# Inverse softmax sums written wide by the vector engine, second query loads issued by the sync engine, narrow exponential blocks copied by the scalar engine

## What was changed

The vector engine's reciprocal now reads the six row sums of a chunk broadcast over 32 columns and writes `linv_wide` itself, in two instructions (192 and 64 columns); GpSimd's two copies and the narrow tile `linv` are gone. The second-wave query loads move from GpSimd's queue to the sync engine's, between the key loads of the second and the third wave. Every block copy that begins at key block 0 is now the scalar engine's; before, heads 1 and 4 of chunks 0 to 3 were the vector engine's (8 copies per image). The wait of `attended` for the output bias is split in two, and GpSimd's weight splitting in the last image waits for the wide reciprocals.

```diff
@@ class Passage
-                        eng = "dve" if k0 or (not wide_unit(n) and h % 3 == 1) else "act"
+                        eng = "dve" if k0 else "act"
@@ sync engine
                     for r, part in enumerate((QKh, QKh, QKl)):
                         load_keys(sp, 1, j, r, part)
+                for j in range(2):
+                    for r, part in enumerate((QKh, QKl, QKh)):
+                        load_queries(sp, 1, j, r, part)
                 sp.wait_ge(qk_lo, NQ * (i + 1))
@@ GpSimd
-            def inverse_wide(i, qc):
-
-                pool.wait_ge(linv_sb, NC * i + qc + 1)
-                if i or qc:
-                    pool.wait_ge(norm_ps, NC * i + qc)
-                g.tensor_copy(linv_wide[:, 0:H, :], linv[:, 0:H].unsqueeze(2).to_broadcast([P, H, D]))
-                g.tensor_copy(linv_wide[:, H:8, :], linv[:, 4:H].unsqueeze(2).to_broadcast([P, 2, D])
-                              ).then_inc(wide_sb, 1)
@@ split_behind
+                pool.wait_ge(wide_sb, NC * (B - 1) + qc + 1)
@@ GpSimd, per image
-                for j in range(2):
-                    for r, part in enumerate((QKh, QKl, QKh)):
-                        load_queries(g, 1, j, r, part)
                 for j in range(2):
                     output_bias(i, j)
                 for qc in range(NC):
-                    inverse_wide(i, qc)
@@ vector engine, blocks_out
-                        if n in (1, 2 * H + 1, H * TPC):
-                            stacks_loaded(dve, i, (1, 2 * H + 1, H * TPC).index(n))
+                        if n == H * TPC:
+                            stacks_loaded(dve, i, 2)
@@ vector engine, inverse_sums
                 if i or qc:
-                    dve.wait_ge(wide_sb, NC * i + qc)
-                v.reciprocal(linv[:, 0:H], ls[:, qc, :]).then_inc(linv_sb, 1)
+                    dve.wait_ge(norm_ps, NC * i + qc)
+                v.reciprocal(linv_wide[:, 0:H, :], ls[:, qc, :].unsqueeze(2).to_broadcast([P, H, D]))
+                v.reciprocal(linv_wide[:, H:8, :], ls[:, qc, 4:H].unsqueeze(2).to_broadcast([P, 2, D])
+                             ).then_inc(wide_sb, 1)
@@ vector engine, attended
-                if k == 0:
-                    dve.wait_ge(tb_sb, 2 * (i + 1))
+                if k % TPC == 0:
+                    dve.wait_ge(tb_sb, 2 * i + k // TPC + 1)
```

More of the change, by code:

```diff
@@ L154, in hybrid_block_kernel @@
         ls = sb("row_sums", [P, NC, H])
-        linv = sb("inverse_sums", [P, 8])
         linv_wide = sb("inverse_wide", [P, 8, D])
@@ L269, in hybrid_block_kernel @@
             "conv_sb e_sb mix_sb T_hi qk_hi v_done exp_sb PT_act norm_cp gexp_sb")
-        chain, qkT_sb, qkT_sb2, lm_sb, attn_sb, attnT_sb, y_sb, veps, xhat_sb, T_lo, qk_lo, mx_sb, PT_dve, linv_sb, at_sb, o_sb = sems(
-            "chain qkT_sb qkT_sb2 lm_sb attn_sb attnT_sb y_sb veps xhat_sb T_lo qk_lo mx_sb PT_dve linv_sb at_sb o_sb")
+        chain, qkT_sb, qkT_sb2, lm_sb, attn_sb, attnT_sb, y_sb, veps, xhat_sb, T_lo, qk_lo, mx_sb, PT_dve, at_sb, o_sb = sems(
+            "chain qkT_sb qkT_sb2 lm_sb attn_sb attnT_sb y_sb veps xhat_sb T_lo qk_lo mx_sb PT_dve at_sb o_sb")
         xtwice_sb = sem("xtwice_sb")
```

## The program it belongs to

```python
def _L1_attn_ref(x, W_qkv, W_proj, b_proj):          # x: layer-normed tokens, 16 x 1024 x 192
    ...                                              # k, q, v: 16 x 1024 x 6 heads x 32
    wei = jnp.einsum('bqhd,bkhd->bhqk', q, k) * scale
    wei = jnp.where(causal[None, None], wei, -jnp.inf)
    wei = jax.nn.softmax(wei, axis=-1)
    out = jnp.einsum('bhqk,bkhd->bqhd', wei, v).reshape(Bq, Tq, H * HS)
    out = jnp.einsum('btf,cf->btc', out, W_proj) + b_proj
    out = jnp.einsum('btf,cf->btc', out, W_proj) + b_proj
    return out
```

## Where the time went without the edit

| | us |
|---|---|
| median of 3 runs | 3472.13 (3471.01 to 3472.13) |
| the profiled execution | 3472.44, its span 3470.6 |
| TensorE matmuls busy (PE) | 3123.4, 90% |
| vector engine busy (DVE) | 2251.7, 65% |
| scalar engine busy (ACT) | 1835.8, 53% |
| GpSimd busy (POOL) | 929.2, 27% |
| 640 copies to PT by the scalar engine | 340.6, mean 0.532 |
| 512 copies to PT by the vector engine | 246.7, mean 0.482 |

### Profiler output for the unedited kernel

One profiled execution on the slowest core, in us unless ns is written; L12 is line 12 of the kernel. 1 busy time (PEld: TensorE's weight loads), 2 busy tenths in 40 slices (PEclk: granted clock), 3 DMA queues, 4 the chain that ended last, 5 costly groups with the idle time before them and its releaser, 6 DMA issues. The chain is left out here.

```text
span 3470.6 us, 72444 instructions
## 1 busy us (share of the span) xinstructions
PE 3123.4 (90%) x26642; PEld 2379.4 (69%) x26642; DVE 2251.7 (65%) x5747; ACT 1835.8 (53%) x3868; POOL 929.2 (27%) x1238
## 2 busy tenths in 40 slices
PE   4998898998988989889898898984999999999995
PEld 1666666666665666656666566663888888888885
DVE  3866677667776677767777677763455555555653
ACT  1546455464563645636446365472555555555553
POOL 2131313313133131230322303252032332323223
PEclk9999999999999999999999999997999999999997
DMA  7545445453454534544446444443576776767663
GB/s 188 135 122 143 110 121 132 127 134 110 124 136 126 134 105 125 154 124 121 114 115 162 126 108 123 109 119 114 172 223 203 220 214 205 219 209 218 216 205 126
DMA packets 250372, 519.82 MB, mean 150 GB/s; under 512 B 70919, under 2 KB 152775, under 8 KB 240377
## 3 DMA queue, kind: packets, MB, share of 16 engines
q1 hardware_dynamic: 212126, 444.13, 45.8%
q0 software_dynamic: 33792, 69.25, 6.9%
q10 hardware_dynamic: 4107, 1.81, 0.3%
HBM read 242.82 MB, written 117.71 MB: 104 GB/s over the span
## 5 line engine op out<-in xcount | busy, mean ns | idle before, releaser
L1050 DVE TENSOR_REDUCE minus_max<-ps 128x1 f32<-128x128 f32 (+7 forms) x768 | 570.3, 749 | 319.2 <-PE ps L1771 315.5
L1468 ACT ACTIVATE p_sb<-ps,minus_max 128x128 f32<-128x128 f32 (+7 forms) x768 | 567.2, 741 | 56.2 <-DVE minus_max L1050 52.5
L1781 PE MATMUL ps<-ident,p_sb 128*128 128x128 f32 x3456 | 551.0, 286 | 40.4 <-ACT p_sb L1468 15.9
L1355 DVE TENSOR_TENSOR g_lo<-g,g_hi 128x512 fp32r<-128x512 f32 x402 | 282.8, 704 | 369.9 <-ACT g_hi L1592 369.9
L1591 ACT ACTIVATE g<-ps,bcur 128x512 f32<-128x512 f32 x402 | 276.6, 688 | 429.4 <-PE ps L1966 429.4
L1781 PEld LDWEIGHTS ps<-ident,p_sb 128*128 128x128 f32 x3456 | 382.6, 146 | 91.3 <-issue 34.6
L1482 ACT ACTIVATE PT<-ps 128x512 f32<-128x512 f32 (+3 forms) x640 | 340.6, 532 | 190.1 <-PE ps L1781 182.1
L1769 PE MATMUL ps<-KS,QS 96*128 96x512 f32 (+3 forms) x1152 | 413.2, 418 | 30.6 <-ACT p_sb L1468 29.4
L1982 PE MATMUL ps<-w_all,g_hi 128*128 x1608 | 434.5, 351 | 0.0
L1646 PE MATMUL ps<-ring,wconv 125*32 125x512 f32 (+1 forms) x3072 | 358.1, 606 | 15.6 <-DMA ring<-padded_scratch 15.6
L845 POOL DMA_INDIRECT got<-expert_rows,slot x256 | 260.0, 1016 | 335.0 <-issue 271.0
(11 more groups left out here) (276 smaller groups left out, 5540.9 us busy)
## 6 DMA issues: line engine op xcount, KB each, us to landing
ring<-padded_scratch SPq DMA_DIRECT2D x576, 204.0 KB
cur<-w_all SPq DMA_DIRECT2D x67, 1536.0 KB, 7.1
routed_rows<-zero_rows SPq DMA_DIRECT2D x67, 384.0 KB, 4.9
xgt<-routed_rows SPq DMA_DIRECT2D x67, 384.0 KB, 4.2
expert_rows<-y_rows SPq DMA_DIRECT2D x67, 384.0 KB, 3.0
padded_scratch<-xpad SPq DMA_DIRECT2D x32, 435.0 KB, 3.5
x_sb<-x SPq DMA_DIRECT2D x16, 768.0 KB, 5.5
KS<-QKh SPq DMA_DIRECT2D x128, 96.0 KB, 2.3
```

What stands on the lines that cost most here:

```text
L1050: v.tensor_reduce(nmx[:, qc, h:h + 1], score_place(n), AX, ALU.max, negate=True).then_inc(mx_sb, 1)
L1355: v.tensor_tensor(g_lo[:, n % 2, :], g32[:, n % 2, :], g_hi[:, n % 2, :].bitcast(F32), ALU.subtract).then_inc(lo_sb, 1)
L1468: a.activation(p_sb[n % NP][:, 0:P * (qc + 1)], score_place(n), ACT.Exp, bias=nmx[:, qc, h:h + 1], accum_out=ls[:, qc, h:h + 1]).then_inc( ...
L1781: last = t.transpose(bank(pass_bank(piece))[:, P * k:P * (k + 1)], p_sb[n % NP][:, P * (k0 + k):P * (k0 + k + 1)], ident[:, :])
```

## Measured

The kernel needs nearly the same time, 0.35% less.

| | before | after |
|---|---|---|
| median | 3473.41 us | 3462.54 us |
| ratio, 95% interval | | 0.9965 [0.9953, 0.9977] |
| profiled execution, its span | 3472.44, 3470.6 | 3468.17, 3466.2 |
| PE / DVE / ACT busy, us | 3123.4 / 2251.7 / 1835.8 | 3148.0 / 2390.4 / 1880.8 |
| POOL busy, us | 929.2 | 810.6 |

(The medians are of nine runs each, the three of before in the table ahead of the prediction among them.) The change makes the kernel 0.35% faster, about 11 us, where 88 us were forecast.

What follows compares the result with a forecast made beforehand. The prediction took TensorE to pace the images, stalled once per image by GpSimd; 83 + 42 - 14 - 15 = 96 us, lowered to 88, gave 3384 us, range 3350 to 3428, with a 0.90 chance of faster by over 0.2%.

Steps and rivals of the forecast that it cites:

- the stall's gain: Early in each image's attention, TensorE's 83.1 us wait for GpSimd's wide inverse sums goes, counted as 83 us gained.
- the price of the reciprocal: Wide reciprocals on the vector engine add 0.4 us per chunk, about as much as it loses in moved copies.
- the bad case: Reciprocal at 3.6 ns per column: about 1 us per chunk, 130 us in all, near 3587 us; chance of slower 0.06.
- some 42 us of slow clock: TensorE's slow clock behind the stall goes with it: 2.8 us per image, 42 us in 15 images.
- The copies: Block copies moved to the scalar engine: a loss, about 0.9 us per image, 14 us in all, for four.
- the four inside it: Four copies of about 0.5 us raise scalar engine work from 8.3 to about 10 us, leaving 2.8 us gain per image.
- The earlier queries: Second queries must land a few us earlier through the sync engine: a loss of 1 us per image, 15 us.

## Afterwards

### Why 88 us were forecast and 11 came

**The main cause.** The change inverts the six row sums of a chunk by reciprocals over 192 and 64 columns, 1.84 us per chunk on the vector engine, and this form alone costs 125.6 us: with the change whole but the sums inverted narrow and then copied wide, the kernel took 3336.9 us in place of 3462.5. The rest of the change gains what was hoped for. With only the query loads moved the kernel took 3357.9 us against 3473.6, 116 less. The cheap widening on the vector engine and the moved copies together give 21 more. The sum is -116 - 21 + 126 = -11.

In another order of steps, the loads moved and the wide reciprocals added, but the copies left, make 3496.7 us; the moved copies then give 34 back. So it is the moved copies, counted as a loss, that put the kernel on the faster side: without them it is 0.7% slower than before. That the forecast of a faster kernel came true is luck to this extent: the stall's gain, which was foreseen, would not have carried the reciprocals.

**The step that failed** is the price of the reciprocal. The prediction said that 192 and 64 columns would cost what an addition of that width does, 0.4 us more per chunk than the narrow one, and so left them out of its sum as balanced by the copies taken off the engine. Measured were 1.343 and 0.495 us, 1.84 in place of 0.18: 1.66 us more, in 128 chunks 212 us of vector time where 50 were reckoned. The moved copies take 62 us off the engine (246.7 to 184.4 us), 3.9 per image. The engine's busy time did not stay level; it rose by 139 us, from 2251.7 to 2390.4.

**Why the rows misled.** The trace before had reciprocals of 1, 6 and 8 columns: 164, 182 and 206 ns. The step from 1 to 6 is 3.6 ns a column and was used for the bad case; the step from 6 to 8 is 12. One column already takes 164 ns, so all three are mostly the fixed part of an instruction.
**The stall: right in cause, near in size.** It was said that GpSimd's query loads and output biases keep the widened sums late, that the 83 us wait would go and that some 42 us of slow clock would go with it, 125 in all. With only the loads moved, TensorE's matmul wait for the sums fell from 83.1 to 20.3 us, its matmul busy time from 3123.4 to 3073.2 with the mean granted clock rising from 0.961 to 0.982, and the time by 116 us. The first image, which has no rows of an image before it to send, shows the same within one trace: from the start of its first to that of its last exponentials it took 70.0 us before the change, and the median image 78.0. With the loads moved the first takes 70.0 and the median one 70.1. After the change they take 78.5 and 78.3: the images lose in the reciprocals what they gained in the stall.

**The copies: wrong sign.** The four copies outside the stalled stretch were counted as 14 us lost, and the four inside it as 2 us per image off what the clock would give back, since the scalar engine would then be the busier one. With the eight copies back on the vector engine the kernel was 34 us slower. So beside the wide reciprocals a copy costs more on the vector engine than on the scalar engine. What the copies do without the wide reciprocals was not measured alone; together with the widening on the vector engine they gave 21 us.

**The earlier queries: no loss seen, and a gain unseen.** 15 us were set aside for second queries that land too late. In the trace after the change TensorE shows no such wait. The opposite holds: with the wide reciprocals but the loads left in GpSimd's queue, TensorE waited 22.8 us in 18 waits before scores, about once per image; one of 2.04 us ended 4.8 us after the last of these loads was issued, and they take 4.4 us to land in the median. Left where they were, the loads would have been the next thing to wait for.

**The change without the slow instruction** would have beaten the forecast: 137 us gained with the narrow form, where 88 were forecast. Neither of the two losses that were set against the stall, 14 and 15 us, is to be seen in it.

**The way to the other side.** The prediction's bad case named the right instruction, at 1 us per chunk instead of 1.66, and gave it 6 chances in 100. It also counted the moved copies as up to 68 us lost, and put a smaller gain against it, the 83 us without the clock. The wide reciprocals alone, on the kernel before, do make it slower: 3521.4 us.

**What the reciprocal's time does.** One more reciprocal of 1.23 us per chunk was put right behind cheap widening copies, so that TensorE waits only 2.3 us for the widened sums. It cost 110 us of the 125.6. Put three units later in the vector engine's order, it cost 60. So most of the cost is not that the norms come late. It is vector time taken at that place, with row maxima, block copies, image statistics and the weighted product behind it. The rest, about 16 us with an uncertainty of about 11, is what is left for the delay of the norms.

The cost reaches TensorE in two forms, longer waits and longer matmuls. The wide reciprocals add 75.6 us to its matmul busy time (3072.4 to 3148.0) for the same 26642 matmuls, with the mean granted clock down from 0.984 to 0.968; only the other 50 us or so are waits. The added reciprocal adds 9 us to that busy time in the later place and 59 in the earlier one, so the 50 us between the places lie in the matmuls. By an estimate from span and mean clock, 3440.0 x 0.025 = 86 us of clock were withheld in the earlier place and 3394.6 x 0.016 = 54 in the later. That makes the slower clock about 32 of the 50 us; what the rest is, and why the clock is lower with the reciprocal in that place, stays open.

### What to carry to other kernels

Price an operation at the width at which it will run. If the trace has it only at a few columns, those rows give the fixed part of the instruction and not its slope, and another operation of the same width is no stand-in: take the range from both, and widen it. Do the costly elementwise operation on the narrow data and broadcast its result with a copy; here 0.63 us did what 1.84 us did. When a change joins several parts, price each by itself: the plain move of six DMA issues per image out of a crowded program order carried more than the whole gain. And look at TensorE's busy time beside its waits: more than half of what the slow instruction cost stood there and in no wait.

### What the runs showed of the hardware that was not expected

- A float32 reciprocal on the vector engine costs 6.6 ns per column at 64 to 192 columns (495 ns for 64, 1230 for 174, 1343 for 192), a widening copy of 192 columns 260 ns.
- The same 1.23 us instruction cost 60 us in one place of the engine's order and 110 in another, 128 times over: 0.47 and 0.86 us of elapsed time each, in kernels whose vector engine is busy for about 70% of the span.
- Between these two places TensorE's waits did not grow, its matmul busy time did, from 3081.4 to 3131.4 us, at a mean granted clock of 0.975 in place of 0.984.
